# Inverse and solve for two batches at once, the out projection in three f16 products, the squares' sum in the key-query bank, and a new order of all steps

**Profile.** One profiled execution on the slowest core, in us unless ns is written; L12 is line 12 of the kernel. 1 busy time (PEld: TensorE's weight loads), 2 busy tenths in 40 slices (PEclk: granted clock), 3 DMA queues, 4 the chain that ended last, 5 costly groups with the idle time before them and its releaser, 6 DMA issues.

```text
span 1410.6 us, 33981 instructions
## 1 busy us (share of the span) xinstructions
PE 1289.4 (91%) x11516; PEld 901.9 (64%) x11516; DVE 1079.0 (76%) x2153; ACT 966.9 (69%) x2129; POOL 630.6 (45%) x726
## 2 busy tenths in 40 slices
PE   3679999999999999999999999999997779999997
PEld 2346676766666676667676766666666546666664
DVE  5587878878797979797888879797966776566565
ACT  2678888897979787978888897979785422222221
POOL 1235445454535354545445554535456378344200
PEclk9899999999999999999999999999999799999999
DMA  3111010101010111101010101010011046454331
GB/s 108 49 31 39 24 39 24 39 24 47 17 47 16 47 43 32 42 24 39 24 39 24 43 20 47 16 47 24 17 40 38 16 136 186 146 157 152 118 99 44
DMA packets 51941, 76.36 MB, mean 54 GB/s; under 512 B 8406, under 2 KB 27256, under 8 KB 51772
## 3 DMA queue, kind: packets, MB, share of 16 engines
q1 hardware_dynamic: 51700, 74.05, 17.5%
q10 hardware_dynamic: 72, 0.14, 0.0%
HBM read 72.85 MB, written 1.32 MB: 53 GB/s over the span
## 4 chain that ended last, share of the span: by engine, by line
PE 62%; DVE 19%; issue 9%; ACT 7%; DMA 1%; DVEq 1%; SPq 0%; POOL 0%; ACTq 0%; POOLq 0%
PE bank L616 12%; PE bank L854 8%; PE products L571 8%; DVE sil L1245 8%; PE products L791 6%; PE products L664 3%; PE products L782 3%; PE products L768 3%; PE bank L696 3%; PE bank L676 3%; DVE u L1318 3%; PE bank L704 3%; DVE t L1305 2%; PE bank L753 2%; PE products L667 2%
## 5 line engine op out<-in xcount | busy, mean ns | idle before, releaser
L616 PE MATMUL bank<-xT,whl 128*128 128x512 f16 x1152 | 309.2, 383 | 11.4 <-DVE sil L1245 11.2
L1245 DVE SCALAR_TENSOR_TENSOR sil<-bank,cw,sil 128x510 f32<-128x510 f32 (+2 forms) x384 | 283.7, 739 | 12.3 <-ACT sil L938 7.0
L1589 POOL COPY t<-eye 128x512 f16<-128x512 f16 x64 | 39.1, 612 | 465.5 <-PE bank L704 465.5
L1305 DVE CAST_PREDICATED t<-levm,bank 128x256 f16<-128x256 uint8 x384 | 166.0, 432 | 94.8 <-PE bank L689 47.0
L1034 ACT ACTIVATE x<-bank 128x256 f16<-128x256 f32 x320 | 125.8, 393 | 101.3 <-PE bank L676 99.3
L1130 ACT ACTIVATE kq<-vtok 128x512 f16<-128x512 f32 x94 | 58.7, 629 | 169.0 <-DVE vtok L1512 168.5
L1318 DVE CAST_PREDICATED u<-levm,bank 128x256 f16<-128x256 uint8 x384 | 163.5, 426 | 0.3
L616 PEld LDWEIGHTS bank<-xT,whl 128*128 128x128 f16 x1152 | 92.7, 98 | 81.8 <-DVE sil L1245 15.9
L676 PEld LDWEIGHTS bank<-t,n 128*128 128x128 f16 x1536 | 82.0, 98 | 94.5 <-DVE t L1305 72.0
L1512 DVE SCALAR_TENSOR_TENSOR vtok<-products,b1s,zs 128x512 f32<-128x512 f32 x94 | 70.4, 749 | 86.3 <-PE products L571 83.2
L676 PE MATMUL bank<-t,n 128*128 128x64 f16 x1536 | 109.6, 194 | 26.1 <-DVE t L1305 24.9
(11 more groups left out here) (209 smaller groups left out, 3223.0 us busy)
## 6 DMA issues: line engine op xcount, KB each, us to landing
grow<-rowsc SPq DMA_DIRECT2D x64, 256.0 KB, 3.4
wt<-wqkvz SPq DMA_DIRECT2D x16, 768.0 KB, 4.5
wms<-wm SPq DMA_DIRECT2D x47, 256.0 KB, 2.8
zs<-gsc SPq DMA_DIRECT2D x36, 256.0 KB, 3.5
wo<-wout SPq DMA_DIRECT2D x16, 256.0 KB, 3.8
zs<-gsc SPq DMA_DIRECT2D x16, 224.0 KB, 3.3
zs<-gsc SPq DMA_DIRECT2D x16, 192.0 KB, 3.2
zs<-gsc SPq DMA_DIRECT2D x18, 160.0 KB, 3.0
```

The lines of the kernel that those rows point to most:

```text
L616: mm = nc.tensor.matmul(dst[:, :], whl[:, h, k, col:col + HD], xT[:, l, k, half * 512:(half + 1) * 512], start=(k == 0 and m == 0), stop=( ...
L1245: nc.vector.scalar_tensor_tensor(out=dst[:, :, late:S], in0=src[:, :, 0:S - late], scalar=cw[:, q, i, 3 - late:4 - late], in1=dst[:, :, la ...
L1305: nc.vector.copy_predicated(halves(t16[:, pair(U)], n)[:, :, :, 0], by4(2 * n, n), packed(X_BANK, n)).then_inc(s_tup, 1)
```

**Old kernel.**

| | us |
|---|---|
| median of 3 runs | 1417.74 |
| lowest and highest run | 1411.81 and 1418.88 |
| span of the profiled execution | 1410.6 |
| TensorE (PE) busy in it | 1289.4 (91%) |
| VectorE (DVE) busy | 1079.0 (76%) |
| ScalarE (ACT) busy | 966.9 (69%) |
| GpSimd (POOL) busy | 630.6 (45%) |

**Task.**

```python
# per batch and value head, in chunks (64 tokens in the reference; the kernel uses 128)
g = cumsum(g)                                    # within the chunk
decay = where(tril, exp(g[:, None] - g[None, :]), 0)
M = where(stril, (k * beta) @ k.T * decay, 0)
T = solve_triangular(I + M, I, lower=True)       # the inverse
v_c = T @ (v * beta);  kcd = T @ (k * beta * exp(g))
for each chunk:                                  # the solve and the state
    attn = (q @ k.T) * decay
    v_new = v_c - kcd @ state
    out = (q * exp(g)) @ state + attn @ v_new
    state = state * exp(g_last) + (k * exp(g_last - g)).T @ v_new
h = out * rsqrt(mean(out * out) + eps)           # the squares' sum
h = norm_w * h * silu(z)
y = h.reshape(B, S, HV * HD) @ W_out.T           # the out projection
x = x + layernorm(y)
x = x + layernorm(experts(layernorm(x)))         # router, top 6 of 32, 2 shared
```

**Patch.** The inverse and the solve take two batches together: the tiles `n16`, `t16`, `u16`, `x16`, `y0`, `rr`, `r1h` and `v0s` hold eight or four matrices instead of four or two, products are issued for both, and each eviction reads a full bank of 512 columns. The small helper that waits per unit (`wait_u`) has a counterpart per pair of batches (`wait_p`). The projection with W_out takes high and low f16 parts of both operands, in three products each; the parts are made on ScalarE (`hth`) and GpSimd (`htl`, and `out_weights` for the weights). The squares' sum (`ss`) goes into `KQ_BANK` instead of `KB_BANK`. The scaling of the carried values (`v0s`) moves from ScalarE to GpSimd. The distance between key-query products and outputs grows from two units to four and five. The order of all steps is one table for a group of four units. Tiles are shared to make room: `hrs` is `hsq`, `hT` is `hz`, the experts' first weights use `wt` and `whl`. The extra instruction that stood before each masked copy of VectorE (`apart`) is gone there.

```diff
-BEHIND = 2
+BEHIND = 4
+LATER = 5
+AHEAD = 6
...
-SLOT = [("u", 0, 0), ("w", 1, 0), ("sqr", 0, 2), ("exb", 0, 0), ("ss", 0, 2), ("xe", 1, 0), ("x", 2, 0), ("t", 1, 0),
...
-FRONT = {
-    (0, 0): [("rest", 1, 1)],
...
+TABLE = [
+    ("y0", 1, 2, 2), ("ss", 0, 0, 2), ("acc", 0, 3, 3), ("g", 1, 2, 2), ("lo", 1, None, 1), ("y1", 1, 2, 2), ("ln", 0, 0, 2),
...
+    ("hi", 1, None, 0), ("hz", 0, 0, 1), ("hsum", 0, 0, 1), ("proj", 0, 3, 2), ("r1h", 0, 2, 1), ("end", 38, None, 2), ("nt", 0, 0, 0),
+]
...
             def x(U, n):
-                N, T = n16[:, third(U)], t16[:, pair(U)]
-                wait_u(pe, s_tup, U, 6, n)
-                for m in range(4):
+                N, T = n16[:, turn(U)], t16[:, turn(U)]
+                wait_p(pe, s_tup, U, 6, n)
+                for m in range(8):
...
             def w(U, n):
...
-                wait_u(pe, s_xev, U, 6, n)
-                wait_u(pe, s_uup, U, 7, n)
+                wait_p(pe, s_xev, U, 6, n)
+                wait_p(pe, s_uup, U, 7, n)
                 if n < 6:
-                    for m in range(4):
+                    for m in range(8):
...
             def y2_(U, c):
-                wait_u(pe, s_r, U, 2, c + 1)
-                for v in range(2):
-                    mm = nc.tensor.matmul(Y_BANK[:, v * P:(v + 1) * P], u16[:, third(U), 2 * v + c], rr[:, v],
+                wait_p(pe, s_r, U, 2, c + 1)
+                for n, (two, v) in enumerate(FOUR):
+                    mm = nc.tensor.matmul(Y_BANK[:, n * P:(n + 1) * P], u16[:, turn(U), 4 * two + 2 * v + c], rr[:, two, v],
...
             def ss(U, _):
                 G, b = U
                 wait_u(pe, s_hsum, U, 1, 1)
-                wait_u(pe, s_acc, (G, b - 1), 1, 1)
-                if unit_index(U) + BEHIND < HQK * B:
-                    wait_u(pe, s_mask, (G, b + BEHIND), 1, 1)
-                for part in (slice(0, 256), slice(256, 512)):
-                    mm = nc.tensor.matmul(KB_BANK[:, part], ones, hsq[:, pair(U), part], start=True, stop=True)
+                wait_u(pe, s_hz, U, 1, 1)
+                for part in (slice(0, 256), slice(256, 512)):
+                    mm = nc.tensor.matmul(KQ_BANK[:, part], ones, hsq[:, parity(U), part], start=True, stop=True)
                 mm.then_inc(s_ss, 1)
...
             def proj(U, _):
...
+                wait_u(pe, s_hth, U, 1, 1)
+                wait_u(pe, s_htl, U, 1, 1)
+                wait_g(pe, s_wos, G, 3, 3)
+                terms = [(v, h, l) for v in range(2) for h, l in PARTS]
                 for c in range(2):
-                    for v in range(2):
-                        mm = nc.tensor.matmul(KB_BANK[:, c * D:(c + 1) * D], hT[:, pair(U), v, c], wo[:, q, v],
-                                              start=(v == 0), stop=(v == 1))
+                    for n, (v, h, l) in enumerate(terms):
+                        mm = nc.tensor.matmul(KB_BANK[:, c * D:(c + 1) * D], hthl[:, parity(U), h, v, c], wohl[:, q, l, v],
+                                              start=(n == 0), stop=(n == len(terms) - 1))
...
+            def high_output(U, _):
+                G, b = U
+                wait_u(act, s_ht, U, 1, 1)
+                wait_u(act, s_op, (G, b - 2), 1, 1)
+                nc.scalar.copy(hthl[:, parity(U), 0].rearrange("p v c i -> p (v c i)"), hT[:, parity(U)]).then_inc(s_hth, 1)
...
             def t(U, n):
-                wait_u(dve, s_wlm, U, 6, n + 1)
+                wait_p(dve, s_wlm, U, 6, n + 1)
...
-                apart(dve)
-                nc.vector.copy_predicated(halves(t16[:, pair(U)], n)[:, :, :, 0], by4(2 * n, n), packed(X_BANK, n)
+                nc.vector.copy_predicated(halves(t16[:, turn(U)], n)[:, :, :, 0], by4(2 * n, n), packed(X_BANK, n)
                                           ).then_inc(s_tup, 1)
...
+            def low_output(U, _):
+                G, b = U
+                wait_u(pool, s_hth, U, 1, 1)
+                wait_u(pool, s_op, (G, b - 2), 1, 1)
+                nc.gpsimd.tensor_tensor(hthl[:, parity(U), 1].rearrange("p v c i -> p (v c i)"), hT[:, parity(U)],
+                                        hthl[:, parity(U), 0].rearrange("p v c i -> p (v c i)"), ALU.subtract).then_inc(s_htl, 1)
...
+            def carried(U, _):
+                (G, b), q = U, U[0][1] % 2
+                wait_p(pool, s_vn, U, 2, 1)
+                wait_u(pool, s_o, (G, b - 3), 1, 1)
+                decay = sc[:, q, C_ELB].rearrange("p v (b c) -> p b v c", c=2)[:, b:b + 2, :, 0:1].to_broadcast([P, 2, 2, P])
+                nc.gpsimd.tensor_tensor(v0s[:, turn(U)], vn[:, turn(U), :, :, 0], decay, ALU.mult).then_inc(s_v0s, 1)
```

More of the change, by code:

```diff
@@ L168, in sequence @@
 def sequence():
[L170 to L183, removed]
+    for n in range(-4, HQK + 4):
+        for what, k, b, lag in TABLE:
+            g = n - lag
+            if b is not None:
+                if 0 <= g < HQK:
+                    yield what, k, ((None, g), b)
+                continue
+            if what == "end" and g != HQK - 1:
+                continue
+            if (-1 if what == "weights" else 0) <= g < HQK:
+                yield what, k, (None, g)
+            if g == 0 and what == "tap" and k % 3 == 2 and k // 3 < GATES:
+                yield "gate", k // 3, (None, 0)
 def shape_constants():
@@ L271, in build @@
         nt = sb("nt", [P, 2, 2, 2, P])
[L272 to L283, removed]
+        at = sb("at", [P, AHEAD, 2, 2, P])
+        qx = sb("qx", [P, AHEAD, 2, 2, P])
+        n16 = sb("n16", [P, 2, 8, P], F16)
+        nl16 = sb("nl16", [P, 2, 8, P], F16)
+        t16 = sb("t16", [P, 2, 8, P], F16)
+        u16 = sb("u16", [P, 2, 8, P], F16)
+        x16 = sb("x16", [P, 8, P], F16)
+        y0 = sb("y0", [P, 2, 2, P], F16)
+        rr = sb("rr", [P, 2, 2, P], F16)
+        r1h = sb("r1h", [P, 2, 2, P], F16)
+        vn = sb("vn", [P, 2, 2, 2, 2, P])
+        first = vn[:].rearrange("p q b v c d -> p (q b v c d)")
+        za, zb, zc = (first[:, n * NT * HV:(n + 1) * NT * HV].rearrange("p (t h) -> p t h", t=NT) for n in range(3))
+        grows = first[:, 768:1024].rearrange("p (a i) -> p a i", a=2)
+        wba_sb = first[:, 1024:1152].rearrange("p (k n) -> p k n", k=KT)
+        v0s = sb("v0s", [P, 2, 2, 2, P])
         hsq = sb("hsq", [P, 2, 512])
         hz = sb("hz", [P, 2, 512])
[L286 to L290, removed]
+        hrs = hsq
+        hT = hz
+        hthl = sb("hthl", [P, 2, 2, 2, 2, P], F16)
+        wms = wt[:].rearrange("p k n -> p (k n)").rearrange("p (r n) -> p r n", r=WR)
         b1s = sb("b1s", [P, NK])
@@ L299, in build @@
         gb = zs[:].rearrange("p q v t -> p (q v t)").rearrange("p (r t) -> p r t", r=GR)
-        lent = [wmhl[:, r] for r in range(HLR)]
-        for whole in (kq[:, 1].rearrange("p b k s -> p (b k s)"), vtok[:, 1].rearrange("p t v d -> p (t v d)"),
+        early = whl[:].rearrange("p h k n -> p (h k n)").rearrange("p (r h n) -> p r h n", r=WR, h=2)
+        lent = [early[:, r] for r in range(WR)]
+        for whole in (sq[:], kq[:, 1].rearrange("p b k s -> p (b k s)"), vtok[:, 1].rearrange("p t v d -> p (t v d)"),
                       qsq[:].rearrange("p q t -> p (q t)"), nt[:].rearrange("p q v c i -> p (q v c i)"),
@@ L369, in wait_u, with wait_p @@
             wait_g(eng, s, (gg, off), 4 * per, per * b + n)
+        def wait_p(eng, s, U, per, n):
+            (gg, off), b = U
+            wait_g(eng, s, (gg, off), 2 * per, per * (b // 2) + n)
         def apart(eng):
@@ L398, in gates_landed @@
             return 16 * sum(1 for m in range(n % GR, n + 1, GR) for _ in tile_experts(HALVES[m][0]))
-        FILL_AT = [i for ahead in (2, 1, 0) for key in sorted(FRONT) for s, i, a in FRONT[key]
-                   if s == "fill" and a == ahead]
+        FILL_AT = [k for ahead in range(4, -4, -1) for what, k, b, lag in TABLE if what == "fill" and lag == -ahead]
         RANK = {n: r for r, n in enumerate(FILL_AT)}
@@ L435, in unit_index, with nth, parity, turn @@
             return B * U[0][1] + U[1]
-        def third(U):
-            return unit_index(U) % 3
-        def pair(U):
+        def nth(U):
+            return unit_index(U) % AHEAD
+        def parity(U):
             return unit_index(U) % 2
+        def turn(U):
+            return unit_index(U) // 2 % 2
         def group_index(G):
@@ L647, in rest, with kk @@
                 projected(F, n, 1).then_inc(s_fill, 1)
-            def kk(U, _):
+            def kk(U, part):
                 (G, b), q = U, U[0][1] % 2
+                if part == 1:
+                    if unit_index(U) <= LATER:
+                        wait_u(pe, s_mask, (G, b - 1), 1, 1)
+                    wait_u(pe, s_acc, (G, b - LATER - 1), 1, 1)
+                    nc.tensor.matmul(KB_BANK.rearrange("p (k c i) -> p k c i", k=2, c=2)[:, :, 0], kq[:, q, b, 0, P:S], kq[:, q, b, :, P:S],
+                                     start=True, stop=True).then_inc(s_kk, 1)
+                    return
                 if unit_index(U) == 0:
```

(39 more changed lines are left out.)

378 lines of the change are left out of this document (164 added, 214 removed), and 21 rows, old and new, of tables (SLOT, TABLE).

**Forecast.** TensorE was taken as the limit in the repeating middle. From 1417 us, 33 for the out projection and 22 for less TensorE idling came off, and 10 for the ends was added: 1372 us, range 1335 to 1412.

**After the run.** New time over old: 0.964, so faster.

The changed kernel takes 1362.44 us (median of 4 runs, 1360.81 to 1365.93) against 1414.78 us of the kernel before beside it (4 runs). The ratio is 0.964, with a 95% interval of 0.9609 to 0.967: 52 us less.

A forecast was written before the change was run, and what follows sets the result against it.

The forecast's parts named there:

- the ends: Both ends of the kernel: pairs start later and drain longer, with little else for TensorE to do; 10 us lost.
- the out projection: TensorE, per unit: twelve f16 products take 1.3 us instead of 1.81 us; 0.5 us saved, 33 us in all.
- Wider evictions: Inverse and solve: evictions half as often, twice as wide, relieve VectorE and ScalarE; TensorE idles 0.35 us less per unit, 22 us.
- The scaling moved to GpSimd: Solve: two scalings of 0.377 us leave ScalarE for GpSimd, counted within ScalarE's 0.8 us per unit.
- The strongest way to slower: Inverse: one chain per pair idles TensorE 0.3 us more at each of 12 evictions, 115 us, about 1472 us; slower 0.07.

The follow-up runs named there:

- the misplaced f16 kernel: Kernel before with only the f16 out projection, the low part on GpSimd ahead of the second carried part: 1747.31 us, ratio 1.236.

**Why the prediction came out right.**

The forecast was 1372 us, within 1335 to 1412 us. The kernel took 1362.4 us against 1414.8 us before (ratio 0.964). The direction and the gain on TensorE were right, but the time came so close partly by luck, since two large errors cancelled: the middle gained 87 us where 55 were forecast, and the ends gave back 35 to 40 us where 10 were.

**The main cause.** TensorE sets the pace in the middle, and it spends 1.35 us less on each of the 64 units: 15.11 instead of 16.46 us from one masked key-query product to the next, over whole turns of four units. 0.93 us of that is waiting that went away (2.32 to 1.39 us per unit). Ahead of the inverse's products it fell from 1.74 to 0.37 us; ahead of the projection fills it rose from 0.06 to 0.52 us. The other 0.42 us is TensorE's own work, the out projection. Undone one at a time, the f16 projection is worth 0.37 us per unit, the wide evictions 0.29 us and the moved scaling 0.37 us.

**The out projection: right on TensorE, but only 8 us of it reached the end.** The forecast was 0.5 us per unit, 1.81 us down to 1.3, worth 33 us. Twelve f16 products take 1.31 us. With the f32 projection put back the middle paid 0.37 us per unit (24 us), and the time rose by only 8 us, 1362.4 to 1370.6 us. The f16 form puts ScalarE and GpSimd between the outputs and the projection. At the end of the attention GpSimd stood at a weight split whose data had not been loaded, and the last projection waited 16 us for its low part. With that end mended f32 instead of f16 cost 26 us.

**Wider evictions: right direction, mis-sized term.** The forecast took 22 us off TensorE's waiting for the relief of VectorE and ScalarE together. To size that relief it took 0.18 us off VectorE and 0.14 us off ScalarE for each pair of narrow evictions, by the durations of the records: 0.433 against 0.68 us, 0.394 against 0.645 us. But consecutive instructions overlap in the records. From start to start a narrow masked copy takes 0.34 us and a wide one 0.61 us, a narrow ScalarE eviction 0.28 and a wide one 0.49 us. So each pair frees about 0.06 us on either, a third of what was counted. The Trainium skill, in "ScalarE: Activation LUTs", section "What ACT_TABLE_LOAD costs", says that ScalarE instructions back to back overlap by about 93 ns; the trace shows somewhat more, 394 - 280 = 114 ns. With each wide eviction cut into two halves the kernel took 1381.3 us, 19 us more. So the relief was counted too large and its worth in time too small.

**The scaling moved to GpSimd: not priced by itself.** It was a part of ScalarE's 0.8 us, and 22 us stood for all of the relief. Put back on ScalarE it cost 22 us alone (1384.8 us), 0.37 us per unit. Whether it is ScalarE's time or the bank that it holds was not told apart.

**The pairs and the new order: left out of the sum.** With the f32 projection and the half-wide evictions together the kernel still needed only 15.80 us per unit, and took 1383.8 us. So 0.66 of the 1.35 us lie in what remained: the pairs, the scaling, the squares' bank and the order. Without the 0.37 us of the scaling it is about 0.3 us, or 19 us in all, if these shares add up, which was not tried. The waits fit the pairs: one chain of levels per two units leaves half as many points at which TensorE stands at a masked copy or an eviction. The pairs were not undone without the order, so their shares stay open. The squares' bank by itself doesn't bring it: moved alone in the old order it cost 16 us. The extra instruction ahead of each masked copy, which the change drops, was not put back alone; but a narrow masked copy repeats every 0.33 to 0.34 us with it and every 0.33 us without it, so it shows no cost.

**The ends: far mis-sized.** The forecast was 10 us for both; they cost 35 to 40. The start lost almost nothing (TensorE is busy 106.5 instead of 107.8 of the first 150 us). At the end of the attention TensorE is idle for 50 us instead of 23, from the sixty-first masked product to the last addition. Of that, 12 to 16 us were taken back by order alone: the last two units waited behind the router's serial chain on VectorE and behind GpSimd's weight splits. With two splits and the gate loads placed later the kernel took 1350.8 us, and with the last units ahead of the router 1346.9 us (ratio 0.9541, 0.9521 to 0.9561), faster than both kernels.

**The strongest way to slower did not occur.** It was that one chain for two units leaves TensorE 0.3 us more idle at each eviction, 115 us in all. Its waits ahead of the inverse's products fell instead, from 1.74 to 0.37 us per unit. The 1472 us given for that case doesn't follow from its own terms: 1372 and 115 make 1487.

**What bounds the middle now.** In the first half of a group's turn taps and masked copies run on VectorE without a gap. With the third tap of each convolution left out the kernel took 1339.5 us, and the waits ahead of the fills fell from 0.52 to 0.23 us per unit.

**What to carry to other kernels.**

Read the worth of an instruction from start to start of a gapless run and not from its record: here wide evictions looked three times better than they were. When several engines share a static order, price the waits inside a unit too, not only its work: 0.93 of the 1.35 us gained per unit was waiting. Where the steps of a loop's turn are uneven, measure over whole turns: here an average over 63 steps gave 1.51 us. And look at the last turn of a loop by itself, because a step that is free in the middle, like the low part on GpSimd, can stand behind a blocked load at the end.

**What the runs showed of the hardware.**

Two element-wise instructions on VectorE and GpSimd that meet slow each other. In the kernel before, the square of the queries on GpSimd took 1894 ns and the key scaling on VectorE 1218 ns. There the two lie 14 us apart (506.5 and 520.7 us). In the new order the scaling starts 0.28 us ahead of the square, and their medians are 1403 and 2875 ns:

```profile
L1560 POOL TENSOR_TENSOR qsq<-kq x16: 1892/2875/2877, 55.3 to 964.2; 128x1024 f32<-128x1024 f32 x16
```

```profile
L1245 DVE TENSOR_TENSOR kq<-sil,sq x16: 1226/1403/1405, 63.0 to 963.9; 128x1024 f32<-128x1024 f32 x16
```

The Trainium skill, in "SBUF — State Buffer", section "SBUF: two separate sides", says that a VectorE instruction with two SBUF inputs and a GpSimd instruction that reads SBUF lock their shared ports against each other. These rows agree with it: GpSimd's instruction is longer by 981 ns, and the two records overlap by 1.1 us (480.66 us is the start of the square, 480.38 us that of the scaling). What this costs in time was not tried.

Where TensorE waited much its granted clock was lower. In the misplaced f16 kernel (1747 us) it was busy for 256 of the 320 us from 300 us on, at a granted clock of 0.89; in the kernels before and after it was busy for 306 and 310 us, at 1.00. What the lower clock costs there was not tried.
